# Edge-count slots of 256 edges instead of 128, summed in PSUM from two one-hot products

### What does this kernel compute?

```python
def _rgcn_conv(x, src, dst, etype, W, root, b):
    x_src = x[src]
    seg = dst * num_rel + etype
    sums = jax.ops.segment_sum(x_src, seg, num_segments=num_nodes * num_rel)
    cnt = jax.ops.segment_sum(jnp.ones((src.shape[0],), dtype=x.dtype), seg, num_segments=num_nodes * num_rel)
    mean = sums / jnp.maximum(cnt, 1.0)[:, None]
    mean = mean.reshape(num_nodes, num_rel, -1)
    out = jnp.einsum('nri,rio->no', mean, W)
    return out + x @ root + b

# _L0_gnn_ref: 8 relations, two such convolutions with a ReLU between
```

### What does the change do?

A slot now holds 256 edges, as two sub-slots of 128. The program always processes 80 slots (160 sub-slots), one behind each chunk. TensorE does four matmuls for a slot, the two sub-slots accumulating in PSUM, and VectorE adds the sum once. VectorE builds both source one-hots and the first destination one-hot of a slot, ScalarE the second. Together with this, the first read-back half is split behind the last chunk (was: beside the last three), `part_back_lo` of the following half stands ahead of the first tile of a half in `add_means` (was: behind it), and SyncE issues the load of the next root weights ahead of the read-backs 1 and 2, which now wait for all stores.

```diff
-SLOT = P
+SLOT = 2 * P
 SLOTS = -(-((EDGES + GROUPS * (SLOT - 1)) // SLOT) // HOTS) * HOTS      # 120, now 80
+SUBS = 2 * SLOTS
@@ SyncE
-            for k in range(STAGES):
-                sp.wait_ge(part_out[k], 16 * len(range(k, BACKS * TILES, STAGES)))
-            sp.wait_ge(part_full, CHUNKS)
-            for h in range(1, BACKS):
-                back_load(h)
             pair_load(U_ROOT2, "L0_gnn_root2")
+
             for k in range(STAGES):
                 sp.wait_ge(part_out[k], 16 * (CHUNKS // STAGES))
-            for h in range(BACKS, HALVES):
-                sp.wait_ge(agg_full, TILES * (h - BACKS + 1))
+            sp.wait_ge(part_full, CHUNKS)
+            for h in range(1, HALVES):
+                if h >= BACKS:
+                    sp.wait_ge(agg_full, TILES * (h - BACKS + 1))
                 back_load(h)
@@ ScalarE: one_hot(s) for every slot (was: odd slots), for the second sub-slot
-                act.activation(apart[i % 2][:, :], dst_iota[:, :], ACT.Square, bias=dst_f[:, s:s + 1], scale=-1.0)
+                act.activation(apart[s % 2][:, :], dst_iota[:, :], ACT.Square, bias=dst_f[:, 2 * s + 1:2 * s + 2], scale=-1.0)
...
             for n in range(CHUNKS):
                 part_rows_hi(0, n)
-                for s in slots_beside(n):
-                    if s % 2 == 1 and s + HOTS < SLOTS:
-                        one_hot(s + HOTS)
+                if n + HOTS < SLOTS:
+                    one_hot(n + HOTS)
...
-                if n == CHUNKS - 3:
-                    part_back_hi(0)
+            part_back_hi(0)
             act.wait_ge(slot_done, SLOTS)
@@ VectorE
-                ins = vec.tensor_scalar(src_hot[k][:, :], dst_iota[:, 0:P], srcl_f[:, s:s + 1], None, ALU.is_equal)
-                if s % 2 == 0:
-                    ins = vec.tensor_scalar(dst_hot[k][:, :], dst_iota[:, :], dst_f[:, s:s + 1], None, ALU.is_equal)
-                ins.then_inc(hot, 1)
+                for half in range(2):
+                    vec.tensor_scalar(src_hot[k][:, half, :], dst_iota[:, 0:P], srcl_f[:, 2 * s + half:2 * s + half + 1], None, ALU.is_equal)
+                vec.tensor_scalar(dst_hot[k][:, 0, :], dst_iota[:, :], dst_f[:, 2 * s:2 * s + 1], None, ALU.is_equal).then_inc(hot, 1)
...
                 for c in range(2):
+                    if layer == 0 and 2 * r + c + 1 < HALVES:
+                        part_back_lo(2 * r + c + 1)
                     for t in range(TILES):
-                        if layer == 0 and t == 1 and 2 * r + c + 1 < HALVES:
-                            part_back_lo(2 * r + c + 1)
...
             for n in range(CHUNKS):
-                for s in slots_beside(n):
-                    add_slot(s)
-                    if s + HOTS < SLOTS:
-                        one_hot(s + HOTS)
+                add_slot(n)
+                if n + HOTS < SLOTS:
+                    one_hot(n + HOTS)
...
-                if n == CHUNKS - 2:
-                    part_back_lo(0)
+            part_back_lo(0)
@@ TensorE, edge_slot(s)
                 for n in range(2):
-                    ins = pe.matmul(ps[:, 2 * (s % 2) + n, 0:HALF], src_hot[k][:, :], dst_hot[k][:, cols_half(n)], start=True, stop=True)
+                    for half in range(2):
+                        ins = pe.matmul(ps[:, 2 * (s % 2) + n, 0:HALF], src_hot[k][:, half, :], dst_hot[k][:, half, cols_half(n)],
+                                        start=(half == 0), stop=(half == 1))
...
             for n in range(CHUNKS):
                 part_rows(0, n, False)
-                for s in slots_beside(n):
-                    edge_slot(s, n % TILES == FULL and s == slots_beside(n)[0])
+                edge_slot(n, n % TILES == FULL)
```

More of the change, by code:

```diff
@@ L49 @@
 BACKS = 3
-SLOT = P
+SLOT = 2 * P
 HOTS = 4
 SLOTS = -(-((EDGES + GROUPS * (SLOT - 1)) // SLOT) // HOTS) * HOTS
-assert HOTS % 2 == 0 and CHUNKS <= SLOTS
+SUBS = 2 * SLOTS
+assert SLOTS == CHUNKS
 HEADS0, HEAD0 = 12, 64
@@ L145, in allocator @@
             return one, pair
-        sorted_dram = dram("edges_sorted", (P * SLOTS, 1), I32)
+        sorted_dram = dram("edges_sorted", (P * SUBS, 1), I32)
         slot_rows_dram = dram("slot_rows", (XSLOTS * SLOT_ROWS, DIM), F32)
@@ L187, in build @@
         gr, _ = allocator(graph)
-        srcl_f = gr("srcl_f", [P, SLOTS], F32)
-        dst_f = gr("dst_f", [P, SLOTS], F32)
+        srcl_f = gr("srcl_f", [P, SUBS], F32)
+        dst_f = gr("dst_f", [P, SUBS], F32)
         dst_iota = gr("dst_iota", [P, COLS], I16)
@@ L197, in build @@
         qk_bias = er("qk_bias", [P, 2 * KD], F32)
-        sorted_sb = er("sorted_sb", [P, SLOTS], I32)
-        part_i = er("part_i", [P, SLOTS], I32)
+        sorted_sb = er("sorted_sb", [P, SUBS], I32)
+        part_i = er("part_i", [P, SUBS], I32)
         zero_row = er("zero_row", [P, DIM], F32)
@@ L232, in build @@
             group_of = srt("group_of", [1, SLOTS], F32)
-            fill_i = srt("fill_i", [P, SLOTS], I32)
+            fill_i = srt("fill_i", [P, SUBS], I32)
         with ExitStack() as here:
@@ L264, in build @@
             aj, _ = allocator(here)
-            src_hot = [aj(f"src_hot{s}", [P, P], BF16) for s in range(HOTS)]
-            dst_hot = [aj(f"dst_hot{s}", [P, COLS], BF16) for s in range(HOTS)]
+            src_hot = [aj(f"src_hot{s}", [P, 2, P], BF16) for s in range(HOTS)]
+            dst_hot = [aj(f"dst_hot{s}", [P, 2, COLS], BF16) for s in range(HOTS)]
             apart = [aj(f"apart{s}", [P, COLS], F32) for s in range(2)]
@@ L418, in build @@
         part_full, part_hi, part_lo = sem("part_full"), sem("part_hi"), sem("part_lo")
-        back_hi = sem("back_hi")
         part_out = sems("part_out", STAGES)
@@ L606, in part_bank @@
             return (4 if layer == 0 else 0) + n % 4
-        def slots_beside(n):
-            return range(n * SLOTS // CHUNKS, (n + 1) * SLOTS // CHUNKS)
         def agg_number(layer, r, c, t):
@@ L1026, in one_hot @@
             def one_hot(s):
-                k, i = s % HOTS, s // 2
-                if i >= 2:
-                    act.wait_ge(hot_b, i - 1)
+                k = s % HOTS
+                if s >= 2:
+                    act.wait_ge(hot_b, s - 1)
                 if s >= HOTS:
                     act.wait_ge(slot_full, s - HOTS + 1)
-                act.activation(apart[i % 2][:, :], dst_iota[:, :], ACT.Square, bias=dst_f[:, s:s + 1], scale=-1.0).then_inc(apart_ready, 1)
-                act.wait_ge(apart_ready, i + 1)
-                act.activation(dst_hot[k][:, :], apart[i % 2][:, :], ACT.Relu, bias=f32(ones_r[:, 0:1]), scale=-1.0).then_inc(hot_b, 1)
+                act.activation(apart[s % 2][:, :], dst_iota[:, :], ACT.Square, bias=dst_f[:, 2 * s + 1:2 * s + 2], scale=-1.0).then_inc(apart_ready, 1)
+                act.wait_ge(apart_ready, s + 1)
+                act.activation(dst_hot[k][:, 1, :], apart[s % 2][:, :], ACT.Relu, bias=f32(ones_r[:, 0:1]), scale=-1.0).then_inc(hot_b, 1)
             def split_hi(u):
@@ L1059, in part_back_hi @@
                     act.activation(hi[:, :, WCOL:OCOL], f32(ones_r[:, 0:TILES * (OCOL - WCOL)]).rearrange("p (t n) -> p t n", t=TILES), ACT.Copy)
-                act.activation(hi[:, :, 0:WCOL], back_rows[h % BACKS][:, :, :], ACT.Copy).then_inc(back_hi, 1)
+                act.activation(hi[:, :, 0:WCOL], back_rows[h % BACKS][:, :, :], ACT.Copy).then_inc(part_hi, 1)
             def convert(layer, r):
@@ L1067, in convert @@
                     act.activation(A_r[:, t, :, :], adj[:, r * TILES:(r + 1) * TILES, t * P:(t + 1) * P], ACT.Copy).then_inc(a_ready, 1)
-            for s in range(1, HOTS, 2):
+            for s in range(HOTS):
                 one_hot(s)
@@ L1473, in _ @@
             order.wait()
-            vec.scalar_tensor_tensor(pos_i[:, :], low_i[:, :], float(SLOTS), sub_i[:, :], ALU.mult, ALU.add).then_inc(pos_ready, 1)
+            vec.scalar_tensor_tensor(pos_i[:, :], low_i[:, :], float(SUBS), sub_i[:, :], ALU.mult, ALU.add).then_inc(pos_ready, 1)
             sg = [1, SLOTS, GROUPS]
@@ L1603, in part_rows_lo @@
                 hi, lo = held[h % 2]
-                vec.wait_ge(part_hi, CHUNKS + n + 1)
+                vec.wait_ge(part_hi, CHUNKS + HALVES + n + 1)
                 vec.tensor_tensor(lo[:, t, :], ps[:, part_bank(1, n), 0:WCOL], f32(hi[:, t, 0:WCOL]), ALU.subtract).then_inc(part_lo, 1)
@@ L1609, in part_back_lo @@
                 hi, lo = places[0][h % BACKS]
-                vec.wait_ge(back_hi, h + 1)
+                vec.wait_ge(part_hi, CHUNKS + h + 1)
                 vec.tensor_tensor(lo[:, :, :], back_rows[h % BACKS][:, :, :], f32(hi[:, :, 0:WCOL]), ALU.subtract).then_inc(part_lo, 1)
@@ L2387, in edge_slot @@
                 pe.wait_ge(hot, s + 1)
-                if s % 2 == 1:
-                    pe.wait_ge(hot_b, s // 2 + 1)
+                pe.wait_ge(hot_b, s + 1)
                 if s >= 2:
@@ L2392, in edge_slot @@
                 for n in range(2):
```

(8 more changed lines are left out.)

### Where does the old version spend its time?

The page is one execution under the profiler, slowest core; times in us unless marked ns, Lnnn a source line. Parts: engine busy times, 40 slices in busy tenths (PEclk is TensorE's granted clock), DMA queues, the critical chain, the costliest instruction groups (busy, mean ns, idle before and its releaser), DMA issues. The chain is left out here.

```text
span 2377.5 us, 32230 instructions
## 1 busy us (share of the span) xinstructions
PE 2109.3 (89%) x12765; PEld 2024.6 (85%) x12765; DVE 1449.3 (61%) x2268; ACT 914.4 (38%) x1212; POOL 452.0 (19%) x230
## 2 busy tenths in 40 slices
PE   4899999999999999999869859788879868999994
PEld 4798999998999999999859859687778857999994
DVE  8655455655763233333568863458884676888885
ACT  1243155555441111121137622125522224777772
POOL 4772400000301434433010023111120010000001
PEclk8899999999999999999969979899989978999997
DMA  3412233333431111110269851110112027999995
GB/s 104 141 35 88 74 112 115 114 116 116 145 134 43 60 41 56 44 61 1 64 208 338 283 193 60 47 45 28 63 54 85 10 110 283 369 367 366 366 370 192
DMA packets 158239, 326.89 MB, mean 137 GB/s; under 512 B 14376, under 2 KB 99336, under 8 KB 158090
## 3 DMA queue, kind: packets, MB, share of 16 engines
q1 hardware_dynamic: 133354, 265.66, 32.0%
q10 hardware_dynamic: 18976, 43.31, 5.1%
q0 software_dynamic: 5760, 15.86, 2.2%
HBM read 278.22 MB, written 46.49 MB: 137 GB/s over the span
## 5 line engine op out<-in xcount | busy, mean ns | idle before, releaser
L622 PE MATMUL banks<-weight_hi,xt_hi 128*128 128x384 f32 (+2 forms) x2208 | 742.5, 336 | 71.1 <-DVE xt_lo L1388 14.3
L625 PE MATMUL banks<-weight_lo,xt_hi 128*128 128x384 f32 (+2 forms) x2208 | 726.7, 329 | 0.0
L626 PE MATMUL banks<-weight_hi,xt_lo 128*128 128x384 f32 (+2 forms) x2208 | 725.9, 329 | 0.0
L622 PEld LDWEIGHTS banks<-weight_hi,xt_hi 128*128 128x128 f32 x2208 | 426.7, 193 | 83.4 <-issue 30.6
L625 PEld LDWEIGHTS banks<-weight_lo,xt_hi 128*128 128x128 f32 x2208 | 426.8, 193 | 0.4 <-issue 0.2
L626 PEld LDWEIGHTS banks<-weight_hi,xt_lo 128*128 128x128 f32 x2208 | 425.6, 193 | 0.0
L1841 DVE TENSOR_TENSOR weight_lo<-weight_raw,weight_hi 128x2304 fp32r<-128x2304 f32 (+2 forms) x153 | 340.4, 2243 | 59.4 <-ACT weight_hi L1124 59.3
L1124 ACT ACTIVATE weight_hi<-weight_raw 128x2304 fp32r<-128x2304 f32 (+2 forms) x153 | 287.4, 1884 | 120.7 <-DMA weight_raw<-L_ffn_w_in 64.4
L825 POOL TENSOR_TENSOR weight_hi<-weight_raw,columns 128x2304 fp32r<-128x2304 f32 (+1 forms) x23 | 95.2, 4137 | 749.3 <-PE banks L622 331.3
L1605 DVE TENSOR_TENSOR held_lo<-banks,held_hi 128x384 fp32r<-128x384 f32 x80 | 44.6, 558 | 213.0 <-ACT held_hi L1052 213.0
L2416 PE MATMUL banks<-held_hi,a_rel 128*128 128x384 f32 (+1 forms) x550 | 170.6, 338 | 3.4 <-ACT a_rel L1067 2.8
(11 more groups left out here) (397 smaller groups left out, 3579.6 us busy)
## 6 DMA issues: line engine op xcount, KB each, us to landing
weight_raw<-L_ffn_w_in SPq DMA_DIRECT2D x102, 1152.0 KB, 7.7
weight_raw<-L_gnn_W_in SPq DMA_DIRECT2D x32, 1152.0 KB, 5.6
weight_raw<-L_ffn_W_in SPq DMA_DIRECT2D x17, 1152.0 KB, 7.3
products<-bias_rows SPq DMA_DIRECT2D x80, 192.0 KB, 1.9
slot_in<-slot_rows ACTq DMA_DIRECT2D x34, 384.0 KB, 5.3
slot_out<-bias_rows ACTq DMA_DIRECT2D x34, 384.0 KB, 6.2
weight_raw<-L_ffn_W_in SPq DMA_DIRECT2D x17, 576.0 KB, 7.3
product_back<-products SPq DMA_DIRECT2D x10, 960.0 KB, 4.7
```

Of the source, the lines that this page charges most:

```text
L622: ins = pe.matmul(dst, s[0], m[0], start=start, stop=False)
L625: pe.matmul(dst, s[0], m[1], start=False, stop=False)
L626: return pe.matmul(dst, s[1], m[0], start=False, stop=stop)
```

### How fast was the old version?

| what | value |
|---|---|
| time, median of 3 runs | 2379.23 us (2378.91 to 2383.81) |
| the profiled execution: time, span | 2379.23 us, 2377.5 us |
| mean granted TensorE clock, whole span | 0.945 |
| stretch 300.00 to 589.50 us (chunks and slots): PE / DVE / ACT busy | 284.72 / 168.77 / 158.96 us of 289.50, PE clock 1.00 |
| stretch 589.50 to 745.00 us (means, first convolution): PE / DVE / ACT busy | 149.15 / 104.40 / 62.78 us of 155.50, PE clock 1.00 |
| count adds into `adj` (L1593) on DVE | 120 of 820 ns |
| slot matmuls (L2393) on PE | 240 |
| first matmul of means: start, PE idle before it | 590.90 us, 2.75 us, until ScalarE's `a_rel` |

### Did it help?

Change in run time: +0.86%.

The changed kernel takes 2405.68 us (2403.42 to 2415.06), the kernel before 2386.86 us in the runs beside it: ratio 1.0086, 95% interval 1.0059 to 1.0113, slower by about 20 us (14 to 27). The forecast was 2387 us, +8 on the 2379.23 us known then; in the runs beside, its median is 7.6 us higher, so 7.6 us of the distance to the forecast lie in the base and the rest in the change.

What follows compares the result with a forecast made beforehand. The prediction took TensorE to bound the stage of chunks and slots. Its terms, 11 - 3 - 3.3 + 4 = +8.7 us, with part of the seam perhaps hidden, gave 2387 us, range 2380.5 to 2393.5.

Steps and rivals of the forecast that it cites:

- the sort: In the sort, two operations of 5.14 us each shrink from 4800 to 3200 elements, TensorE waiting right behind: -3.3 us.
- the engine that bounds the stage: Chunks and slots: TensorE bounds, busy 284.72 of 289.50 us; VectorE's 40 count adds and ScalarE's added one-hot work are slack.
- the price of the matmuls: Chunk stage: slot matmuls go from 240 to 320; 40 chunks with one slot get four each, 40 x 0.28 = +11 us.
- the waits won back: Chunk stage: TensorE's waits for a count add, 3.1 us in all, vanish with one slot per chunk: -3 us.
- the price of the seam: Hand-over to means: late half 0 split about +1.5 us, TensorE's stall at its fifth bank about +2.5; part may hide.
- the later halves fit: Means stage: read-back halves after the fifth-bank stall should fit, with about 1 us to spare each.
- The other outcome that the forecast named: Whole kernel: seam hidden, fewer slot switches and waits win back over 3 us; 2381 us, within the band (same: chance 0.23).

### Why the forecast fell short

**What slowed the kernel.** The change has two parts, and each was measured alone. The rearranged hand-over from the chunk stage to the means stage (the seam) costs +9.8 us (6.4 to 13.1) when only it is put into the kernel before; its trace places it there, +10.3 us between the last chunk eviction and the last mean. It is the main cause of the miss: the forecast gave it +4 us. The 256-edge slots with the old seam cost +8.6 us (5.5 to 11.9). Of these the traces place +6.2 us in the chunk stage (288.1 us in three kernels without them, 294.3 to 294.4 us in five with them); a shorter sort and shorter means give 3.0 us back, so +3.2 us are placed and some 5 us are not. The forecast had +4.7 us for these slots (11 for the matmuls, less 3 for waits and 3.3 for the sort). So the seam missed by 5.8 us and the slots by 3.9 us, and the slots' miss lies in the part that is not placed. Together +18.4 us, of the +20 us (14 to 27) measured. The forecast, 2387 us, was +8 on a kernel then timed at 2379.23 us; the kernel before took 2386.86 us in the runs beside the changed one.

**Right: the engine that bounds the stage.** TensorE sets the chunk stage. The forecast counted only TensorE's work in the chunk stage. Forty count adds of 0.82 us went from VectorE, and beyond the waits below nothing was gained there: VectorE waits for TensorE, 117.6 us in total (before 96.3), and TensorE is busy for all of 294.3 us. ScalarE's work was put at 205 us and came to 190 us, slack as well.

**Right: the price of the matmuls.** The forecast was 40 times 0.28 us, 11 us, since 40 chunks now get four slot matmuls in place of two. After the change all chunks have the 3.73 us period; the mean of the two periods before is 3.59 us by the 0.28 us difference, and 79 times the 0.135 us between is 10.7 us.

**Slightly off: the waits won back.** -3 us was forecast from TensorE's 3.1 us of waits for a count add. 10.7 - 6.2 = 4.5 us came back. Before, 11 of the 79 periods were longer than the rest of their kind, at 4.01 to 4.26 us; the wait list named 3.1 us of that.

**Right in kind, smaller in size: the sort.** -3.3 us was forecast from the sort's two operations over `past`, with TensorE waiting right behind them. They fell from 5.14 to 3.47 us each, 3.3 us, but the value evictions started only 1.8 us earlier (at 73.9 us in the kernel with the slots alone, before at 75.7 us). VectorE now waits 2.48 us there for TensorE's queue, where before it stood idle for 0.79 us and waited for no engine (rows of the kernel with the slots alone):
```profile
70.05 0.19 DVE L1477 TENSOR_SCALAR slot_group<-group_of 1x80 int32<-1x80 f32 x1
72.72 0.59 DVE L1484 MEMSET kv_hi<- 128x640 f32 x1 [2.48 <-PEq L661]
```

**The step that failed: the price of the seam.** The forecast gave it +4 us, as 1.5 us at the first matmul of the means and 2.5 us at the fifth tile, and let "a part" of it hide. It cost 9.8 us in the changed kernel's trace and 10.3 us with the seam alone. The stalls stood where they were expected, and the idle time of the first was sized rightly (4.10 us in place of 2.75). The second, put at 2.5 us, was 5.64 us of idle time. Three things were mis-sized or missing:
- The read-back of half 1 was put 3 us later. It was split 12.2 us after the last eviction instead of 6.3 us, 5.9 us later. It is issued 2.6 us behind the start of that eviction (before 1.0 us), as it now waits for all stores, and its split starts 9.6 us behind the issue (before 5.3 us), with 2.3 MB of root weights issued ahead of it. With only the load order put back the fifth-tile stall was gone, but 0.90 and 2.61 us of idle time came later in its place; with only VectorE's order put back a stall of 4.02 us stood one tile later. So both orders carry it.
- The low part of a read-back half, VectorE's subtraction in `part_back_lo`, was priced at 2.15 us, from a row where GpSimd was idle. Behind the root weights GpSimd splits them at the same time, and the operation took 3.90 us here and up to 6.32 us with the load order put back. The kernel before had rows of 3.73 and 5.69 us for it, in the same stretch; reading only the shortest one made this term too small. The Trainium skill, "SBUF — State Buffer", section "Who interferes with whom", says that a VectorE instruction with two SBUF inputs contends with a GpSimd instruction that reads SBUF. This operation has two such inputs, and the rows agree.
- The clock was left out. Idle time rose from 2.75 + 0.69 to 4.10 + 5.64 us, by 6.3 us; the other 3.5 us of the 9.8 came with TensorE busy at a granted clock below 1.00. Just behind the second stall 10 us held 42 matmuls at a mean clock of 0.71, against 59 in the next 10 us: 17 matmuls of about 0.17 us, 2.9 us by that estimate. Behind the first, the starts stand 0.32 us apart in place of 0.18 us from 613.66 to 616.68 us, another 1.4 us; the two estimates together are a little more than the 3.5 us. The kernel before, after its 2.75 us of idle time, had no such starts (granted clock 1.00).

**Right: the later halves fit.** The forecast saw no further stall. Behind the second stall TensorE had no named wait left in that stage.

**The other outcome that the forecast named** was 2381 us, with the seam hidden and more waits won back than 3 us. The waits did give 4.5 us, but the seam was not hidden: TensorE was idle for 4.10 and 5.64 us in it.

**What stays open.** Three things.
- Some 5 us of the slots' cost. The kernel with the slots alone ends the second convolution 5.7 us later than the kernel before, and 3.3 us later when its HBM tensors lie as before; the timed differences are +8.6 and +7.4 us. But the kernel before, with only its HBM tensors moved and no instruction changed, ended it 3.5 us later too, so one profile each does not place these microseconds. Part may lie in the last stage, which took 452.7 to 464.0 us over eight profiles and did not follow the slots or the places of the HBM tensors.
- The start. In the changed kernel's profile the five operations of the first normalisation ended 5 us later than before. So it was in the three kernels that have the slots together with the late half 0, and in neither part alone, with no code changed in them. Whether that belongs to the +20 us is not shown; the two parts, each without it, already add to +18.4 us.
- The attention stage. Its +12 us in the profile of the changed kernel is not part of the +20 us as far as the runs show: with only the load order or only VectorE's order of the seam put back, the same code took 155.8 and 154.6 us there, against 154.6 us before.

### What carries over to other kernels?

When TensorE bounds a stage, as it did here, work taken from VectorE is worth nothing by itself; count only the matmuls added and the waits that end, and price a matmul by the distance of starts. A change in the order at a stage boundary deserves the same care as the main edit: price each load by when it will be issued and what shares its queue, each vector operation by its rows beside the engines that will then be active, and add the matmuls that run at the lower clock after a new idle time. A stretch that differs in one profile without changed code is scatter until a second kernel shows it.

### What did the runs show of the hardware?

**A start-up race worth 5 us.** The first normalisation is five VectorE operations of 128x768. In the changed kernel they ended 5 us later than before, with no code changed in them. The first rows before, VectorE's and GpSimd's:
```profile
14.86 0.68 DVE L1368 TENSOR_SCALAR xn_rows<-x_rows,norms 128x768 f32<-128x768 f32 x1
15.46 0.68 DVE L1368 TENSOR_SCALAR xn_rows<-x_rows,norms 128x768 f32<-128x768 f32 x1
16.05 4.39 DVE L1368 TENSOR_SCALAR xn_rows<-x_rows,norms 128x768 f32<-128x768 f32 x1
15.99 4.02 POOL L825 TENSOR_TENSOR weight_hi<-weight_raw,columns 128x2304 fp32r<-128x2304 f32 x1 [8.47 <-DMA weight_raw<-L_mix_W_qkv_in]
```
and after:
```profile
15.13 0.68 DVE L1359 TENSOR_SCALAR xn_rows<-x_rows,norms 128x768 f32<-128x768 f32 x1
15.73 4.38 DVE L1359 TENSOR_SCALAR xn_rows<-x_rows,norms 128x768 f32<-128x768 f32 x1
15.43 4.26 POOL L818 TENSOR_TENSOR weight_hi<-weight_raw,columns 128x2304 fp32r<-128x2304 f32 x1 [7.89 <-DMA weight_raw<-L_mix_W_qkv_in]
```
An operation that started 0.2 us or more ahead of GpSimd's first split took 0.68 us; one that started beside a split took 4.38 to 5.40 us, and one that started 0.04 us ahead, in the kernel with the load order put back, 4.48 us. Before, two of the five went ahead, after only one. The five took 15.2 us where VectorE led GpSimd by 0.79 to 1.13 us (five profiles) and 19.9 us in the changed kernel, where it led by 0.30 us; the two other kernels with the slots and the late half 0, which led by 0.61 and 0.64 us, took 20.0 us. GpSimd starts when its weights have landed and VectorE's chain when the input has, so two transfers decide the lead. The Trainium skill, "SBUF — State Buffer", section "SBUF: two separate sides", says that a VectorE operation in a two-port mode and GpSimd lock a port pair against each other for a whole instruction. The two steps of the duration agree; which mode this operation ran in no run here shows. Whether the changed kernels lose this race always, or did so by chance, these runs do not tell.

**What an idle time does to the clock.** After 2.75 and 2.15 us of idle time at this seam the next matmuls started 0.18 us apart, at the full clock. After 4.10 us the lower clock (starts 0.32 us apart) came in all four kernels that had it: at the first matmul in two (0.66 us), and within 1 us behind a first matmul of 0.41 us in the two others. After 2.61 us, in the kernel with the load order put back, it came too, 1.1 us behind the first matmul.

**A vector operation's price depends on its neighbour.** The same split of 128x1920 took 2.15 us alone and 3.17 to 6.32 us beside GpSimd's work on the weights.
